# Graph update with residual and norm: who issues the row-by-row gathers, and what ScalarE's queue issues

## The chip, the cores and the metric

One NeuronCore of a Trainium2 chip runs the kernel. The metric is the device time of one execution in microseconds, as the median of several. TensorE is PE here, VectorE DVE, ScalarE ACT, GpSimd POOL, and SyncE SP.

## The reference

```python
src, dst = edge_indices.T                      # 25000 edges, sorted by dst
edge_input = concatenate([x[src], x[dst]], -1) # x: 100000 x 128, float32
h = relu(edge_input @ msg_w1 + msg_b1)
messages = segment_sum(h @ msg_w2 + msg_b2, dst, 100000)
u = relu(concatenate([x, messages], -1) @ upd_w1 + upd_b1)
y = x + u @ upd_w2 + upd_b2
out = (y - mean(y)) / sqrt(var(y) + 1e-5)      # each row of 128
```

## The kernel before

Nodes come in 49 groups of 2048 (`GROUPS`), 16 rows in a partition; edges in 49 groups of 512. Every node is computed as if it had no edges and its row is stored. For each edge group the rows `x[src]` and `x[dst]` are gathered, messages are summed along the sorted destinations by a scan, and the last edge of each destination gives the corrected row, which is scattered over the plain one. `step(t)` of each engine does the nodes of group t, the edges of group t-1, and what is left of groups before; there are 50 steps (`STEPS`), t = 0 to 49. The order inside a step is written out by hand for each engine, and engines meet at semaphores only.

- **PE**: `turn` (L440) transposes x, `node_pre` and `ends_pre` multiply with the first weights (L445 to L448), `rows_out` with the second (L480), `message` (L500) is the folded message product.
- **ACT**: copies transposed tiles (`copy_turned`, L585), does relus (`node_relu` L593, `edge_relu` L599, `ends_relu` L618), the message's bias (`message_bias`, L622), and normalises 15 of a step's 20 blocks (`ACT_RUNS`, L611): 0 to 10 and, with `last=True`, 11 to 14.
- **DVE**: the low parts (`low_part`, L697), residual and statistics (L713, L718), 5 of the 20 blocks (`DVE_RUNS`, L738), the scan (`sum_edges`, L757) and `edge_update` (L765).
- **POOL** does nothing but indirect DMAs, one for each column of 128 rows: in `gather_rows` (L923) 4 source and 4 destination columns for a group, in `scatter` (L949) 4 of output. Gathers run ahead in rings of 8 groups (`AHEAD`). Once it is past group `LATE` = 7, POOL scatters two groups after each second gathered one, so the last seven groups (27 columns) are scattered after all gathers. Before it scatters group g it waits for `dve_normed` of that group and for the store of nodes g+1; the last two groups also wait for the store of the last nodes (`z_stored`).
- **SP** issues everything else in one queue: for each step x of group t+3 (`load_x`, L285), each second step the flags of two groups (`load_same`, L292), and the store of nodes t-2 (`store`, L308), behind a wait for both engines that normalise it. Between them it fetches seven of the source columns row by row, in place of POOL (`BY_ROW`: groups 6, 12, ... 42, the last column): it loads the row numbers of 20 or 24 rows into registers (`load_numbers`, L311), and issues one DMA of 512 B for each row (`rows_by_row`, L318). The edges of the short last column, 40, are handled so too, and their outputs are stored by SP and ACT, 20 each (`scatter_last_rows`, L267).

The first step: SP loads six pieces of edge lists; DVE casts them (L827, L828), PE transposes them (`turn_lists`), DVE makes the index tables (L830 to L839), and only then come the first `low_part` and the first product.

```python
for t in range(STEPS + 2):
    ...
    gather_by_row(rows)
    if has_nodes(t - 2):
        normed(t - 2)
    rows = numbers_of(t + 1)
    if has_nodes(t - 2):
        store(t - 2)
```

## Time and profile before

| | us |
|---|---|
| median of 3 runs | 739.03 (738.48 to 739.15) |
| the profiled execution | 740.22 |
| its span, first to last instruction | 738.6 |
| granted TensorE clock, mean | 0.986 |
| PE / DVE / ACT / POOL busy, share of the span | 94% / 93% / 88% / 75% |
| DMA moved | 148.44 MB, 201 GB/s |

Busy time is the union of an engine's instructions. Instructions of DMA issue are not counted as busy, except POOL's indirect DMAs. POOL's 75% leaves out a pause of 0.3 us ahead of each DMA that the profile puts down to "issue". SP does no work that counts, so its load is read from the times of its issues alone.

### The profile page before, as it was taken

The numbers are of one execution on the slowest core, as the hardware profiler recorded it, in microseconds if no ns is written. First come the engines' busy times: TensorE is split into PE (matmuls) and PEld (weight loads), VectorE is DVE, ScalarE is ACT, GpSimd is POOL, SyncE is SP. The second block draws the span as 40 slices with busy tenths as digits, with TensorE's granted clock in tenths as the row PEclk, the third lists the DMA queues.
The fourth block names the chain that finished last, engine by engine and source line by source line (L and its number), as shares of the span: only waits on it lengthen the run. The fifth ranks groups of instructions, "written<-read, shape, count | busy, mean of one in ns | idle before, by whom it ended". The sixth has DMA issues, their size and how long they took to land. (4 is left out here: it accounts for less than half of the span.)

```text
span 738.6 us, 17776 instructions
## 1 busy us (share of the span) xinstructions
PE 697.9 (94%) x4521; PEld 581.6 (79%) x4521; DVE 686.0 (93%) x1507; ACT 652.9 (88%) x1429; POOL 557.0 (75%) x589
## 2 busy tenths in 40 slices
PE   1999999999999999999999999999999999999960
PEld 1788888888888888888888888888888888888840
DVE  4799999999999999999999999999999999999961
ACT  1699999999999999999999999999999999999971
POOL 6777777777777777777777777777777777777776
PEclk9999999999999999999999999999999999999995
DMA  5755675665665665675575666576476566563332
GB/s 157 250 171 178 203 260 183 226 231 192 219 230 185 229 225 179 215 244 180 195 251 194 206 228 205 167 253 222 165 241 221 177 233 234 169 239 115 130 137 99
DMA packets 43069, 148.44 MB, mean 201 GB/s; under 512 B 15275, under 2 KB 18030, under 8 KB 30425
## 3 DMA queue, kind: packets, MB, share of 16 engines
q1 hardware_dynamic: 22323, 110.88, 41.2%
q0 software_dynamic: 18496, 36.40, 18.1%
q8 instruction: 37, 0.61, 0.3%
q14 instruction: 65, 0.53, 0.2%
q10 hardware_dynamic: 2148, 0.02, 0.2%
HBM read 84.71 MB, written 64.25 MB: 202 GB/s over the span
## 5 line engine op out<-in xcount | busy, mean ns | idle before, releaser
L611 ACT ACTIVATE node_z<-node_z,shift,scale 128x128 f32<-128x128 f32 x735 | 303.3, 489 | 0.0
L949 POOL DMA_INDIRECT out<-edge_z,out_t x195 | 190.7, 978 | 60.0 <-issue 58.6
L923 POOL DMA_INDIRECT dst_x<-in_x,dst_t x187 | 177.3, 948 | 57.1 <-issue 54.6
L923 POOL DMA_INDIRECT src_x<-in_x,src_t x180 | 171.7, 954 | 54.9 <-issue 51.9
L480 PEld LDWEIGHTS out_ps<-w_out,node_u 128*128 128x128 f32 x1568 | 206.7, 192 | 6.8 <-ACT node_u L593 0.7
L480 PE MATMUL out_ps<-w_out,node_u 128*128 128x128 f32 x1568 | 206.8, 275 | 0.1
L718 DVE BATCH_NORM_STATS2 stats<-node_z 128x6 f32<-128x256 f32 x392 | 149.8, 424 | 1.8
L697 DVE TENSOR_TENSOR node_xT<-turned_ps,node_xT 128x512 fp32r<-128x512 f32 x196 | 134.5, 686 | 9.1 <-ACT node_xT L585 2.6
L593 ACT ACTIVATE node_u<-pre_ps,b_u 128x512 f32<-128x512 f32 x196 | 133.9, 683 | 4.2 <-PE pre_ps L448 4.0
L713 DVE TENSOR_TENSOR node_z<-out_ps,node_x 128x512 f32<-128x512 f32 x196 | 133.2, 680 | 2.3 <-PE out_ps L480 2.2
L585 ACT ACTIVATE node_xT<-turned_ps 128x512 fp32r<-128x512 f32 x196 | 115.1, 587 | 7.3 <-PE turned_ps L440 7.3
L440 PE MATMUL turned_ps<-ident,node_x 128*128 128x128 f32 x784 | 118.5, 274 | 0.0
L445 PE MATMUL pre_ps<-node_xT,upd_parts 128*128 128x512 f32 x196 | 114.2, 583 | 0.0
L440 PEld LDWEIGHTS turned_ps<-ident,node_x 128*128 128x128 f32 x784 | 97.2, 142 | 16.6 <-issue 0.2
L467 PE MATMUL out_ps<-b_parts,ones 128*128 128x512 bf16 x245 | 93.9, 383 | 0.0
L448 PE MATMUL pre_ps<-node_xT,upd_parts 128*128 128x512 f32 x196 | 82.8, 422 | 0.3 <-DVE node_xT L697 0.2
L446 PE MATMUL pre_ps<-node_xT,upd_parts 128*128 128x512 f32 x196 | 77.3, 394 | 0.0
L757 DVE TENSOR_TENSOR_SCAN summed<-same,summed,edge_ps 128x512 f32<-128x512 bf16 x48 | 60.6, 1262 | 3.3 <-ACT edge_ps L622 3.3
L599 ACT ACTIVATE edge_u<-edge_pre,b_u 128x512 f32<-128x512 f32 x49 | 35.5, 725 | 29.9 <-DVE edge_pre L765 29.3
L738 DVE TENSOR_SCALAR edge_z<-edge_z,scale,shift 128x128 f32<-128x128 f32 x196 | 59.8, 358 | 0.0
L480 PE MATMUL out_ps<-w_out,edge_u 128*128 128x128 f32 x392 | 52.0, 276 | 4.0 <-ACT edge_u L599 4.0
L448 PEld LDWEIGHTS pre_ps<-node_xT,upd_parts 128*128 128x128 f32 x196 | 37.0, 189 | 23.2 <-DVE node_xT L697 16.9
(97 smaller groups left out, 968.6 us busy)
## 6 DMA issues: line engine op xcount, KB each, us to landing
node_x<-in_x SPq DMA_DIRECT2D x49, 1024.0 KB
out<-node_z SPq DMA_DIRECT2D x48, 1024.0 KB
src_x<-in_x SPq DMA_DIRECT2D x936, 0.5 KB
same<-goes_on SPq DMA_DIRECT2D x24, 256.0 KB
out<-edge_z,out_t POOLq DMA_INDIRECT x195
dst_x<-in_x,dst_t POOLq DMA_INDIRECT x187
src_x<-in_x,src_t POOLq DMA_INDIRECT x180
out<-node_z SPq DMA_DIRECT2D x1, 832.0 KB
```

The lines of the kernel that those rows point to most:

```text
L440: c = pe.transpose(turned_ps[:, bank, j * P:(j + 1) * P], rows[:, q, first + j, :], ident[:, :])
L445: pe.matmul(to, weight[LOW], xT[:, HIGH, :], start=start, stop=False)
L448: return pe.matmul(to, weight[HIGH], xT[:, LOW, :], start=False, stop=stop)
L480: y = pe.matmul(out_ps[:, bank, j * P:(j + 1) * P], u[:, j * P:(j + 1) * P], w_out[:, :], start=False, stop=(j == QUAD - 1), skip_group_ch ...
L585: act.activation(to, turned_ps[:, place % 2, :], ACT.Copy).then_inc(turn_copied, 1)
L593: act.activation(node_u[:, k % 2, :], pre_ps[:, k % 2, :], ACT.Relu, bias=b_u[:, :]).then_inc(u_done, 1)
L611: scaled = act.activation(z, z, ACT.Identity, bias=shift[:, t % 2, b:b + 1], scale=scale[:, t % 2, b:b + 1])
L697: dve.tensor_tensor(to[:, LOW, :], turned_ps[:, place % 2, :], to[:, HIGH, :], ALU.subtract).then_inc(low_made, 1)
L713: dve.tensor_tensor(z, out_ps[:, place % 2, :].rearrange("p (j f) -> p j f", j=QUAD), rows, ALU.add).then_inc(z_done, 1)
L718: s = dve.bn_stats(stats[:, t % 2, b0 + j:b0 + j + 2, :].rearrange("p b s -> p (b s)"), z[:, j:j + 2, :].rearrange("p b f -> p f b"))
L923: pool.indirect_dma_start(to[:, j, :], None, x[:, :], bass.IndirectOffsetOnAxis(ap=index[:, c + j:c + j + 1], axis=0)).then_inc(done, 16)
L949: pool.indirect_dma_start(out[:, :], bass.IndirectOffsetOnAxis(ap=index[:, j:j + 1], axis=0), rows[:, j, :], None, bounds_check=N - 1, oob ...
```

## The change

- Eleven source columns instead of seven come row by row: the last column of groups 4, 8, ... 44, at 32 rows a step (four steps a column, with none left free between columns). POOL issues four indirect DMAs fewer.
- DVE makes byte offsets of the row numbers once (`list_at`, number times 512), and x and the output are addressed as bytes, so that a loaded number is the address. The register instruction ahead of each row's DMA is gone.
- ACT's queue, not SP's, issues the stores of nodes, x from group 3 on and the flags: the store behind `ends_relu`, x and flags behind `message_bias`. SP keeps the first loads, the rows and its half of the last stores.
- POOL scatters lumps of four groups (`LUMP`), starting later (`LATE` 9, `EDGE_RING` 14); the last nine groups are scattered behind all gathers. The first three groups' indices (`FIRST`), not two, come by direct loads.
- First step: PE transposes nodes 0 and 1 ahead of the lists, DVE casts the lists and makes the first low part ahead of the tables, and nine of twelve copies of the bias are dropped (the DMA repeats them).
- Last step: blocks 6 to 10 of the last nodes are normalised by DVE ahead of the scan, and 11 to 14 by ACT ahead of the last edge relu; before, ACT did all nine behind it.

```diff
-EDGE_RING = 10
-LATE = 7
+EDGE_RING = 14
+LATE = 9
+LUMP = 4
-FIRST = 2
-BY_ROW_STEPS = (24, 20, 24, 20, 20, 20)
-BY_ROW_LAST = 42
+FIRST = 3
+BY_ROW_STEPS = (32, 32, 32, 32)
+BY_ROW_FIRST, BY_ROW_LAST = 4, 44
...
+    x_bytes, out_bytes = (rows.rearrange("n f -> (n f)").bitcast(U8) for rows in (x, out))
...
             def rows_by_row(to, index, first, done):
                 for p, i in enumerate(index):
-                    sp.dma_start(to[first + p:first + p + 1, :], x[bass.ds(i, 1), :]).then_inc(done, 16)
+                    sp.dma_start(to[first + p:first + p + 1, :].bitcast(U8),
+                                 x_bytes[bass.ds(i, ROW)].rearrange("(a f) -> a f", a=1)).then_inc(done, 16)
...
+            sp.wait_ge(list_at_made, 2)
             rows = numbers_of(0)
-            for t in range(STEPS + 2):
-                if has_nodes(t + 3):
-                    load_x(t + 3)
-                if (t + 1) % 2 == 0 and 2 <= t + 1 < GROUPS:
-                    load_same(t + 1)
+            for t in range(STEPS):
                 gather_by_row(rows)
-                if has_nodes(t - 2):
-                    normed(t - 2)
                 rows = numbers_of(t + 1)
-                if has_nodes(t - 2):
-                    store(t - 2)
...
+            turn(0, 0)
+            turn(0, 1)
             turn_lists()
...
                 if edges:
                     ends_relu(t)
+                if has_nodes(t - 2):
+                    normed(t - 2)
+                    store(t - 2)
...
                 if edges:
                     message_bias(t)
+                if t == 0:
+                    act.wait_ge(goes_on_out, 16)
+                    load_same(0)
+                if has_nodes(t + 3):
+                    load_x(t + 3)
+                if (t + 1) % 2 == 0 and 2 <= t + 1 < GROUPS:
+                    load_same(t + 1)
                 if nodes:
                     node_relu(t, 3)
                 if has_nodes(t - 1):
                     normalise(t - 1, ACT_RUNS[1])
+                if t == GROUPS:
+                    normalise(GROUPS - 1, ACT_RUNS[3], last=True)
...
             edge_relu(GROUPS)
-            normalise(GROUPS - 1, ACT_RUNS[2])
-            normalise(GROUPS - 1, ACT_RUNS[3], last=True)
+            normed(GROUPS - 1)
+            store(GROUPS - 1)
             deviation(GROUPS)
...
                     normalise_first(t - 1)
+                    normalise(t - 1, ACT_RUNS[2])
                     normalise_second(t - 1)
...
-                for j in range(QUAD):
-                    c = dve.tensor_copy(b_split[:, k, j:j + 1, :], part)
-                c.then_inc(split_made, 1)
+                dve.tensor_copy(b_split[:, k:k + 1, :], part).then_inc(split_made, 1)
...
             weights_low_part(0, upd1_parts, w_upd1, upd1_in, 16)
+            cast_lists()
+            low_part(0, 0)
             make_tables()
+            make_list_at()
...
-                if g > LATE and (g - LATE) % 2 == 1:
-                    scatter_group(g - LATE - 1)
-                    scatter_group(g - LATE)
-            for g in range((GROUPS - LATE) // 2 * 2, GROUPS):
+                if g > LATE and (g - LATE) % LUMP == LUMP - 1:
+                    for k in range(g - LATE - LUMP + 1, g - LATE + 1):
+                        scatter_group(k)
+            for g in range((GROUPS - LATE) // LUMP * LUMP, GROUPS):
                 scatter_group(g)
```

ACT's queue in a step from the middle, before:

```order
L618 ACTIVATE edge_h<-edge_ps,b_h 128x512
L585 ACTIVATE node_xT<-turned_ps 128x512
L611 ACTIVATE node_z<-node_z,shift,scale 128x128 x4
L622 ACTIVATE edge_ps<-edge_ps,b_fold 128x512
L593 ACTIVATE node_u<-pre_ps,b_u 128x512
```

and with the change:

```order
L635 ACTIVATE edge_h<-edge_ps,b_h 128x512
L602 DMA out<-node_z 128x2048
L572 ACTIVATE node_xT<-turned_ps 128x512
L628 ACTIVATE node_z<-node_z,shift,scale 128x128 x4
L639 ACTIVATE edge_ps<-edge_ps,b_fold 128x512
L579 DMA node_x<-in_x 128x2048
L610 ACTIVATE node_u<-pre_ps,b_u 128x512
```

The store now stands between the edge relu and a copy, x (and each second step the flags, L586, behind it) between the message's bias and the node relu.

ACT's queue at the end of the program, before (L599 is the last edge relu):

```order
L622 ACTIVATE edge_ps<-edge_ps,b_fold 128x512
L611 ACTIVATE node_z<-node_z,shift,scale 128x128 x2
L599 ACTIVATE edge_u<-edge_pre,b_u 128x512
L611 ACTIVATE node_z<-node_z,shift,scale 128x128 x9
L605 ACTIVATE std<-stats,eps 128x4
```

and with the change (L616 is that relu, L628 the normalising):

```order
L639 ACTIVATE edge_ps<-edge_ps,b_fold 128x512
L628 ACTIVATE node_z<-node_z,shift,scale 128x128 x6
L616 ACTIVATE edge_u<-edge_pre,b_u 128x512
L602 DMA out<-node_z 128x2048
L622 ACTIVATE std<-stats,eps 128x4
```

The store of the last nodes stands behind the relu alone.

PE's start with the change (L494 and L495 transpose the lists, L424 the nodes, L429 to L432 are the first product); before, the eight L440 stood behind the lists:

```order
L424 MATMUL turned_ps<-ident,node_x 128x128 x8
L494 MATMUL edge_ps<-ident,list_rows_f 128x128
L495 MATMUL edge_ps<-ident,list_rows_f 128x68
L494 MATMUL edge_ps<-ident,list_rows_f 128x128
L495 MATMUL edge_ps<-ident,list_rows_f 128x68
L494 MATMUL edge_ps<-ident,list_rows_f 128x128
L495 MATMUL edge_ps<-ident,list_rows_f 128x68
L429 MATMUL pre_ps<-node_xT,upd_parts 128x512
```

The first product now follows the lists directly.

## Rows read from the trace of the kernel before

**Rows 1.** Windows view: us, busy us (instructions) of each engine, granted clock, DMA, GB/s.
```profile
304.00:318.00 14.00, 14.00 (x94) 11.71 (x93) 13.70 (x31) 13.13 (x30) 10.64 (x12) 1.00 0.55 187
```

**Rows 2.** The page, costliest groups, POOL: busy us, mean ns | idle before, releaser.
```profile
L949 POOL DMA_INDIRECT out<-edge_z,out_t x195 | 190.7, 978 | 60.0 <-issue 58.6
L923 POOL DMA_INDIRECT dst_x<-in_x,dst_t x187 | 177.3, 948 | 57.1 <-issue 54.6
```

**Rows 3.** Timeline of POOL's end: start us, us, instruction [idle before <-releaser].
```profile
725.86 0.97 POOL L949 DMA_INDIRECT out<-edge_z,out_t  x1 [0.30 <-issue]
727.66 0.97 POOL L949 DMA_INDIRECT out<-edge_z,out_t  x1 [0.83 <-DMA out<-node_z]
...
735.32 0.97 POOL L949 DMA_INDIRECT out<-edge_z,out_t  x1 [0.30 <-issue]
```

**Rows 4.** Timeline, the end of the other engines.
```profile
716.32 0.88 ACT L611 ACTIVATE node_z<-node_z,shift,scale 128x128 f32<-128x128 f32 x2
716.43 1.28 DVE L757 TENSOR_TENSOR_SCAN summed<-same,summed,edge_ps 128x512 f32<-128x512 bf16 x1 [3.30 <-ACT edge_ps L622]
...
718.52 0.72 ACT L599 ACTIVATE edge_u<-edge_pre,b_u 128x512 f32<-128x512 f32 x1 [1.32 <-DVE edge_pre L765]
719.15 3.55 ACT L611 ACTIVATE node_z<-node_z,shift,scale 128x128 f32<-128x128 f32 x9
...
722.73 0.33 SPq L308 DMA_DIRECT2D out<-node_z  x1
```

**Rows 5.** Timeline, one middle step.
```profile
305.70 0.69 ACT L618 ACTIVATE edge_h<-edge_ps,b_h 128x512 f32<-128x512 f32 x1 [0.28 <-PE edge_ps L448]
...
319.78 0.69 ACT L618 ACTIVATE edge_h<-edge_ps,b_h 128x512 f32<-128x512 f32 x1 [0.29 <-PE edge_ps L448]
...
320.37 0.59 ACT L585 ACTIVATE node_xT<-turned_ps 128x512 fp32r<-128x512 f32 x1
...
322.38 0.64 ACT L622 ACTIVATE edge_ps<-edge_ps,b_fold 128x512 f32<-128x512 f32 x1
...
322.95 0.68 ACT L593 ACTIVATE node_u<-pre_ps,b_u 128x512 f32<-128x512 f32 x1
...
324.02 1.05 PE L480 MATMUL out_ps<-w_out,node_u 128*128 128x128 f32 x8
```

**Rows 6.** Waits view: us in total, times, longest us.
```profile
ACT edge_u L599 <- DVE edge_pre L765: 29.3, 48, 1.3
```

**Rows 7.** Chain of waits, a piece on ACT: start us, us, what.
```profile
691.78 0.02 ACTq L592
...
692.32 0.54 ACT node_xT L585
```

**Rows 8.** By line: durations in ns, min/median/max, first and last start.
```profile
L308 SPq DMA_DIRECT2D out<-node_z x48: 332/374/381, 77.9 to 722.7; - x48
...
L285 SPq DMA_DIRECT2D node_x<-in_x x49: 333/365/1045, 4.7 to 650.7; - x49
...
L292 SPq DMA_DIRECT2D same<-goes_on x25: 323/456/1959, 25.4 to 676.8; - x25
```

**Rows 9.** By line and timeline: SP's rows of x, and its loads of numbers.
```profile
L318 SPq FUSED_REGOPS  x976: 37/37/51, 28.3 to 659.8; - x196
...
L311 SPq TENSOR_LOAD <-list_rows x46: 1380/1456/1797, 26.2 to 645.4; - x46
...
299.05 9.77 SPq L318 DMA_DIRECT2D src_x<-in_x  x24
```

**Rows 10.** By line: ACT's stores of single rows at the end, durations in ns.
```profile
L267 ACTq DMA_DIRECT2D out<-edge_z x20: 89/224/524, 727.0 to 734.6; - x20
```

**Rows 11.** Timeline of the first step: DVE and PE.
```profile
14.36 0.34 DVE L827 CAST list_rows_f<-list_rows 128x384 f32<-128x384 int32 x1
...
16.12 1.91 PE L440 MATMUL turned_ps<-ident,node_x 128*128 128x128 f32 x8
...
17.87 0.79 PE L445 MATMUL pre_ps<-node_xT,upd_parts 128*128 128x512 f32 x1
```

More of the change, by code:

```diff
@@ L255, in scattered_to, with last_numbers, scatter_last_rows @@
             return 16 * QUAD * (g // EDGE_RING + 1) - 16 * (g == GROUPS - 1)
-        def scatter_last_rows(eng, kind, first, n, done):
+        def last_numbers(eng, kind, first, n):
             eng.wait_ge(out_rows_made, 1)
-            c, g = COLS - 1, GROUPS - 1
+            c = COLS - 1
             _, index = nc.values_load_multi_w_load_instructions(
                 out_rows[c % P:c % P + 1, first:first + n], engines=[kind],
-                min_val=0, max_val=N - 1, skip_runtime_bounds_check_because="what lies outside of the output is skipped")
+                min_val=0, max_val=ROW * (N - 1), skip_runtime_bounds_check_because="what lies outside of the output is skipped")
+            return index
+        def scatter_last_rows(eng, index, first, done):
+            g = GROUPS - 1
             eng.wait_ge(dve_normed, g + 2)
@@ L285, in load_x @@
                 sp.dma_start(node_x[:, q], rows).then_inc(x_in[q], 16)
-            def load_same(g):
-                q, n = g % RING, min(2, GROUPS - g)
-                wait(sp, sum_done, g - RING + 2)
-                row = goes_on[EDGES * g:EDGES * (g + n)].rearrange("(a w) -> a w", a=1).partition_broadcast(P)
-                sp.dma_start(same[:, q:q + n, :].rearrange("p g w -> p (g w)"), row).then_inc(same_in[q // 2], 16)
-            def normed(t):
-                sp.wait_ge(act_normed, t + 1)
-                sp.wait_ge(dve_normed, t + 1)
-            def store(t):
-                q = t % RING
-                if t == 0:
-                    full = (NODES - SHORT) // ROWS
-                    for a, b in ((0, full // 8 * 8), (full // 8 * 8, full)):
-                        rows = out[a * ROWS:b * ROWS, :].rearrange("(p j) f -> p j f", j=ROWS)
-                        sp.dma_start(rows, node_z[a:b, q]).then_inc(z_stored[q], 16)
-                    return
-                rows = out[first_node(t):first_node(t) + NODES, :].rearrange("(p j) f -> p j f", j=ROWS)
-                sp.dma_start(rows, node_z[:, q]).then_inc(z_stored[q], 16)
             def load_numbers(c, what, first, n):
                 _, index = nc.values_load_multi_w_load_instructions(
-                    list_rows[c % P:c % P + 1, c // P, what, first:first + n], engines=[mybir.EngineType.SP],
-                    min_val=0, max_val=N - 1, skip_runtime_bounds_check_because="it is the number of a row of x")
+                    list_at[c % P:c % P + 1, c // P, what, first:first + n], engines=[mybir.EngineType.SP],
+                    min_val=0, max_val=ROW * (N - 1), skip_runtime_bounds_check_because="a row of x begins there")
                 return index
@@ L525, in step @@
                 nodes, edges = has_nodes(t), has_edges(t)
-                if nodes:
+                if nodes and t:
                     turn(t, 0)
@@ L529, in step @@
                     rows_out(t - 1, 3)
-                if nodes:
+                if nodes and t:
                     turn(t, 1)
@@ L585, in copy_turned, with load_x, load_same, normed @@
                 act.activation(to, turned_ps[:, place % 2, :], ACT.Copy).then_inc(turn_copied, 1)
+            def load_x(t):
+                q = t % RING
+                if t >= RING:
+                    act.wait_ge(z_done, out_place[t - RING, 3] + 1)
+                rows = x[first_node(t):first_node(t) + NODES, :].rearrange("(p j) f -> p j f", j=ROWS)
+                act.dma_start(node_x[:, q], rows).then_inc(x_in[q], 16)
+            def load_same(g):
+                q, n = g % RING, min(2, GROUPS - g)
+                wait(act, sum_done, g - RING + 2)
+                row = goes_on[EDGES * g:EDGES * (g + n)].rearrange("(a w) -> a w", a=1).partition_broadcast(P)
+                act.dma_start(same[:, q:q + n, :].rearrange("p g w -> p (g w)"), row).then_inc(same_in[q // 2], 16)
+            def normed(t):
+                act.wait_ge(act_normed, t + 1)
+                act.wait_ge(dve_normed, t + 1)
+            def store(t):
+                q = t % RING
+                if t == 0:
+                    full = (NODES - SHORT) // ROWS
+                    for a, b in ((0, full // 8 * 8), (full // 8 * 8, full)):
+                        rows = out[a * ROWS:b * ROWS, :].rearrange("(p j) f -> p j f", j=ROWS)
+                        act.dma_start(rows, node_z[a:b, q]).then_inc(z_stored[q], 16)
+                    return
+                rows = out[first_node(t):first_node(t) + NODES, :].rearrange("(p j) f -> p j f", j=ROWS)
+                act.dma_start(rows, node_z[:, q]).then_inc(z_stored[q], 16)
             def node_relu(t, k):
@@ L768, in step @@
                 nodes, edges = has_nodes(t), has_edges(t)
-                if nodes:
+                if nodes and t:
                     low_part(t, 0)
```

45 lines of the change are left out of this document (29 added, 16 removed).

## The prediction

> **What bounds the kernel.** I read first how busy each engine is in a stretch from the middle. In 14.00 us PE is busy 14.00, DVE 13.70, ACT 13.13 and POOL 10.64 [rows 1]; from one edge relu to the next is 14.08 us [rows 5]. So PE and DVE set the step, with little left on ACT. POOL looks free, but its groups in the page show a pause of 0.3 us ahead of every indirect DMA, put down to "issue" [rows 2]: a gather costs 948 ns and that pause, 1.25 us, a scatter 978 and the pause, 1.28 us. There are 383 gathers (L923, the 16 by the first index tables among them) and 195 scatters: 479 + 249 = 728 us, the whole span of 738.6 but for the start. Hence the second view, POOL's end: it scatters without a hole up to 725.86, waits 0.83 us instead of 0.30 for the store of the last nodes, and issues seven more, the last ending at 736.29 [rows 3]. The reader is to see **two chains that end together**: POOL's own work (only 0.53 us of waiting in it), and the compute chain: last edge relu, nine blocks normalised by ACT from 719.15 on, store issued at 722.73 [rows 4], landing, seven scatters. From the issue of that store to POOL's end it is 13.56 us. A change must shorten both.
>
> **The change, part by part.**
>
> *POOL.* Four gathers fewer: 4 x 1.25 = 5.0 us. The wait of 0.53 goes if the store comes earlier. POOL's end by its own work: 736.3 - 5.5 = **730.8**. The lumps change the order alone. With gathers ahead of scatters for longer, the last gather ends near 4 + 379 x 1.25 + 144 x 1.28 = 662 us, some 45 us before its step, so none is late; groups 36 to 48, 51 columns, follow, and need stores of a step or more before, except the last two.
>
> *The end of the compute chain.* Before, the store waits for nine blocks behind the relu of 718.52. Now DVE takes five of them ahead of the scan, where it sat idle for 3.30 us (ACT's nine took 3.55, so five have room), and ACT does four behind the two of 716.32, ending near 717.2 + 4 x 0.39 = 718.8 [rows 4]. The relu starts then instead of at 718.52, and the store goes out near 719.1 instead of 722.73: **-3.6 us**.
>
> *The start.* The first product starts at 17.87, right behind eight transposes of 1.91 us, which now stand ahead of the lists, in PE's wait for them [rows 11]: -1.9 us. The casts start at 14.36; nine dropped copies of the bias could bring them forward by about a microsecond, but nothing shows that the lists have landed by then, so I count nothing; two new DVE instructions for the offsets, 0.34 each as the casts, stand ahead of the second low part and have cover. Bounds: 0 (another load of step 0 is late next) and 2.9; I take **-1.9**, the row itself. The third pair of index loads, ACT's first DMAs, costs about a microsecond in which ACT waits for weights anyway.
>
> Compute chain: 736.3 - 3.6 - 1.9 = **730.8**, the same as POOL's. So whatever the 49 steps now cost more comes on top.
>
> *ACT's issues.* This is the term that decides. A store takes 0.37 us to issue, x 0.37, flags 0.46, every second step [rows 8]: 0.97 us a step, 47 us in all. The trace has no large DMA on ACT beside its compute, so its price is bounded from both sides: nothing, if covered, and all of it. For cover: the chain of waits shows a semaphore instruction of L592, that of a node relu, at 691.78, while the copy that stands ahead of that relu in the queue starts only at 692.32 [rows 7]. So ACT's sequencer is ahead of its engine. The store has the 0.59 us from the relu's start at 319.78 to the copy at 320.37; 0.37 and two waits fit in. X has the 0.57 from the bias at 322.38 to the node relu at 322.95; x with flags, 0.83 and a gap, is 0.3 over, each second step. PE first needs that relu's result at 324.02, 0.39 us after its end [rows 5], and ACT then waits 29.3 us in 48 steps, 0.61 each, for DVE [rows 6]. Both take up the 0.3. By the rows nothing lies on the path; as x has taken up to 1.05 and flags up to 1.96 us [rows 8], I take 0.02 us a step, **+1.0 us**.
>
> *SP's rows.* 24 rows take 9.77 us, 0.415 each, with a register instruction of 0.037 us and its gap in each [rows 9]. That goes: 0.33 to 0.38 are left. 32 of them are 10.6 to 12.2 us, and a load of numbers is 1.38 to 1.80: 12.0 to 14.0 a part against 14.08 a step. SP has no other work then, and needs no room: nothing on the path.
>
> The Trainium skill ("DMA: Bandwidth & Descriptors", rules for kernel authors) says to coalesce small transfers, since under 64 KB one pays mostly overhead, which speaks against 512 B rows; by it the column would cost SP 128 overheads. It does, and the rows of SP say that they are paid on a queue for which nobody waits.
>
> **Sum:** 0.53 + 5.0 off POOL, 3.6 + 1.9 off compute, 1.0 on: the span goes from 738.6 to 734.1. The profiled execution took 740.2, 1.2 above the median of 739.0; I take the same 4.5 off the median: **734.5 us**. A measurement can tell about 0.2% from no change, 1.5 us.
>
> **The rivals.**
>
> *Collisions on ACT.* SP now issues rows nearly without pause while ACT issues its own. The only stretch where both did shows one of ACT's issues at 524 ns against a median of 224 [rows 10]: 0.30 us more. If that comes to 0.1 us a step that nothing covers, it is 4.9 us, not 1.0: 738.4. The Trainium skill ("Perfetto Trace Analysis", DMA Instruction, HWDGE) has a lock of one descriptor generator for which a sequencer waits; that 524 agrees with it. For: the load with flags is already over its cover. Against: 0.61 us a step of slack behind it.
>
> *ACT issues only when its engine is empty (the slower side).* If a DMA starts when the instruction before has ended, and the next ACTIVATE only after it, the copy of 320.37 starts at 320.47 + 0.37 + a gap, 0.55 us late, and DVE, full at 13.70 of 14.00, gets its input late; the node relu then is 1.1 us late, and PE, which had 0.39 to spare, waits 0.7. It decides from 5.5 / 49 = 0.11 us a step on. At 0.7 us a step it is 34 us: 773 less the 5.5 of the start and end, 768. Against it stands the row of L592 alone, which is a wait and not a DMA.
>
> *Rows stay dear (slower too, and the change not doing what it says).* If a row of 512 single bytes costs what 128 words did, 0.415, a part is 13.3 + 1.5 = 14.8 us. SP's first row is at 28.3 now [rows 9], and near 22 with less ahead of it; 44 parts are then done at 673. The relu of 319.78 is step 21's, so step 45's is near 657.5, and its transposes of source rows some 6 us before: 22 us of stalls, some 757. It decides from 0.39 a row on.
>
> *No change.* POOL's DMAs, 574 of them, grow by 10 ns through the busier queues: 5.7 us, which eats the gain: 739 to 740.
>
> **How the numbers follow.** Forecast, both chains at 730.8 and a small tax: 0.60, 733 to 736. Collisions: 0.14, 736 to 739.5, mostly still faster. Empty engine: 0.10. Dear rows: 0.06. POOL slower: 0.05. What is left, 0.05, lies on both sides. Predicted time 734.5. The lower end is POOL's own work without any tax, 733.5, and an indirect DMA that is a little cheaper: 732.5; the upper takes in the collisions and the case of no change: 739.5. The slower cases, 0.16, are left out. Faster: 0.60 + 0.11 + 0.03 = 0.74; the same: 0.08; slower: 0.10 + 0.06 + 0.02 = 0.18.
>
> **What would show it.** Right: 574 indirect DMAs at 1.25 and 1.28, POOL's end near 731 to 732 without a wait over 1 us, the last store issued near 717 to 718, the first product near 16.0, 14.1 us between edge relus, SP's 32 rows in under 12.3 us, and ACT's wait for DVE ahead of L616 smaller by a third at most. Wrong: a step of 14.2 us or more, with ACT's wait for DVE gone, is the second rival; SP rows at 0.41 and PE waiting for `src_by_row` the third; POOL's pause over 0.3 the fourth; a first product still near 17.9 would say that the start was bound by something else.

## The result and the profile after

The changed kernel took 736.62 us (median of 22 runs, 736.09 to 740.38), the kernel before 738.88 (22 runs, 738.23 to 740.56): 2.3 us less. The ratio, 0.9974 with a 95% interval of 0.9968 to 0.9981, goes by the means (737.0 and 739.0 us) and says 1.9 us, 1.4 to 2.4. The time is inside the forecast range, but the gain is half of the 4.5 us forecast or a little less. The profiled execution took 736.34 us with a span of 734.7; that of before had 740.22 and 738.6. The pair of profiles so differs by 3.9 us, the medians by 2.3: the execution profiled before was 1.3 above the median of its kernel.

GpSimd's end after, in the timeline (start us, us, instruction, idle before it), answers to [rows 3]:

```profile
713.90 0.98 POOL L992 DMA_INDIRECT out<-edge_z,out_t  x1 [0.30 <-issue]
718.38 0.97 POOL L992 DMA_INDIRECT out<-edge_z,out_t  x1 [3.50 <-issue]
...
731.17 0.97 POOL L992 DMA_INDIRECT out<-edge_z,out_t  x1 [0.30 <-issue]
```

There are 574 indirect DMAs, the last ending at 732.14, and one hole: 3.50 us instead of 0.30 ahead of the last eleven. "issue" hides its cause, since the wait ends in a load and a branch on GpSimd's own sequencer. Eleven from the end is group 46 (four scatters each for 46 and 47, three for 48), and group 46 waits for the store of nodes 47. The end of the other engines, in the timeline, answers to [rows 4]:

```profile
712.58 0.69 ACT L635 ACTIVATE edge_h<-edge_ps,b_h 128x512 f32<-128x512 f32 x1 [0.30 <-PE edge_ps L432]
712.64 0.34 ACTq L602 DMA_DIRECT2D out<-node_z  x1
...
715.28 2.40 ACT L628 ACTIVATE node_z<-node_z,shift,scale 128x128 f32<-128x128 f32 x6
717.59 0.71 ACT L616 ACTIVATE edge_u<-edge_pre,b_u 128x512 f32<-128x512 f32 x1
717.71 0.34 ACTq L602 DMA_DIRECT2D out<-node_z  x1
```

The store of nodes 47 is issued at 712.64, and GpSimd's next scatter starts 5.74 us later. The Trainium skill ("Perfetto Trace Analysis", DMA Instruction, HWDGE) says that such a record holds the issuing and not the movement of the data. The rows agree: the record takes 0.34 us for 1 MB, while the one who needs the data goes on 5.74 us after its start. The store of nodes 48 goes out at 717.71, 5.02 earlier than before, and group 47, which needs it, starts at 723.48 with no more than the 0.30.

That this could happen stood in the trace of before, in two rows of the timeline that I had not read:

```profile
712.16 0.33 SPq L308 DMA_DIRECT2D out<-node_z  x1
...
721.94 0.97 POOL L949 DMA_INDIRECT out<-edge_z,out_t  x1 [0.30 <-issue]
```

The second is group 46's first scatter (725.86 of [rows 3] is its fourth, 727.66 the first of group 47), the first the store of nodes 47. 712.16 + 5.74 = 717.90: GpSimd had 4.0 us of slack there, less than the 5.5 that I took off its work.

The two profiles differ in one thing more, which no edit made. A stretch of the last step, before and then after (windows view: us, busy us of PE, PEld, DVE, ACT, POOL, granted clock, DMA, GB/s):

```profile
710.50:714.00 3.50, 2.93 (x6) 1.82 (x6) 2.59 (x9) 2.01 (x6) 2.86 (x3) 0.51 0.39 149
```

```profile
710.50:714.00 3.50, 2.42 (x9) 1.49 (x9) 3.47 (x13) 3.20 (x9) 2.59 (x4) 1.00 0.28 108
```

Before, TensorE's granted clock was at its lower level here, 0.50, from 710.55 to 713.97; in the 4.5 us ahead PE had been busy for 2.03 us, and after the change for the same 2.03 without a fall. The products of the last edges took 0.63 us each instead of 0.40, and from the last scan but one to the last it was 12.75 us instead of 11.55. So 1.2 of the 5.02 us by which the last store came earlier are the clock of the profiled execution of before.

The middle of the kernel: windows of 304 to 318 us as in [rows 1], and ScalarE's wait for VectorE as in [rows 6]:

```profile
304.00:318.00 14.00, 13.88 (x92) 11.70 (x93) 13.69 (x31) 13.12 (x30) 10.65 (x12) 1.00 0.59 201
```

```profile
ACT edge_u L616 <- DVE edge_pre L796: 22.5, 45, 1.1
```

The load on every engine is the same, and ScalarE's slack behind its node relu went from 29.3 to 22.5 us, a quarter less. How its queue issues, in a middle step of the timeline, answers to [rows 5]:

```profile
319.31 0.69 ACT L635 ACTIVATE edge_h<-edge_ps,b_h 128x512 f32<-128x512 f32 x1 [0.30 <-PE edge_ps L432]
319.37 0.34 ACTq L602 DMA_DIRECT2D out<-node_z  x1
320.11 0.60 ACT L572 ACTIVATE node_xT<-turned_ps 128x512 fp32r<-128x512 f32 x1
...
321.72 0.34 ACTq L579 DMA_DIRECT2D node_x<-in_x  x1
321.76 0.48 ACT L628 ACTIVATE node_z<-node_z,shift,scale 128x128 f32<-128x128 f32 x1
322.10 0.58 ACTq L586 DMA_DIRECT2D same<-goes_on  x1
322.14 0.64 ACT L639 ACTIVATE edge_ps<-edge_ps,b_fold 128x512 f32<-128x512 f32 x1
322.79 0.69 ACT L610 ACTIVATE node_u<-pre_ps,b_u 128x512 f32<-128x512 f32 x1
```

Every issue runs beside an ACTIVATE. X is even issued before the bias behind which it stands has started (321.72 against 322.14), so the sequencer is an instruction ahead and x and flags have two ACTIVATEs as cover. By line (min/median/max in ns, first and last start), answering to [rows 8, 9]:

```profile
L579 ACTq DMA_DIRECT2D node_x<-in_x x46: 334/339/947, 25.1 to 660.4; - x46
```

```profile
L309 SPq DMA_DIRECT2D src_x<-in_x x1448: 221/222/1976, 24.1 to 658.5; - x181
```

```profile
L302 SPq TENSOR_LOAD <-list_at x48: 1447/2177/3205, 21.9 to 668.6; - x48
```

SyncE's rows start 0.315 us apart where nothing holds them up (median over all), its load of 32 numbers takes 2.18, and from its first load to its last there are 646.7 / 47 = 13.8 us a part, of a step of 14.09: rows are in time, with 0.3 us to spare.

The start, TensorE's second three products, before and then after; [rows 11] have the first:

```profile
20.02 0.78 PE L445 MATMUL pre_ps<-node_xT,upd_parts 128*128 128x512 f32 x1
20.59 0.61 PE L446 MATMUL pre_ps<-node_xT,upd_parts 128*128 128x512 f32 x1
21.02 0.42 PE L448 MATMUL pre_ps<-node_xT,upd_parts 128*128 128x512 f32 x1
```

```profile
15.78 0.78 PE L429 MATMUL pre_ps<-node_xT,upd_parts 128*128 128x512 f32 x1
...
17.91 0.78 PE L429 MATMUL pre_ps<-node_xT,upd_parts 128*128 128x512 f32 x1
18.48 0.63 PE L430 MATMUL pre_ps<-node_xT,upd_parts 128*128 128x512 f32 x1
18.91 0.63 PE L432 MATMUL pre_ps<-node_xT,upd_parts 128*128 128x512 f32 x1
```

The first product came 2.09 us earlier, the first scan only 1.35 (39.71 against 41.06).

### The profile page after: what moved, and what is told of

Its sections match the earlier page's. It is cut to its first block and busy times, and to the rows that moved or that the text cites. A ratio compares the mean times of both kernels' runs of the same rounds, so it can differ in the third digit from the quotient of the medians.

```text
span 734.7 us, 17699 instructions
## 1 busy us (share of the span) xinstructions
PE 694.7 (95%) x4440; PEld 580.0 (79%) x4521; DVE 686.8 (93%) x1506; ACT 653.2 (89%) x1424; POOL 551.4 (75%) x585
## 5 line engine op out<-in xcount | busy, mean ns | idle before, releaser
L628 ACT ACTIVATE node_z<-node_z,shift,scale 128x128 f32<-128x128 f32 x730 | 300.7, 486 | 0.0
L966 POOL DMA_INDIRECT dst_x<-in_x,dst_t x183 | 173.4, 947 | 55.8 <-issue 54.9
L966 POOL DMA_INDIRECT src_x<-in_x,src_t x172 | 163.6, 951 | 52.5 <-issue 49.4
L610 ACT ACTIVATE node_u<-pre_ps,b_u 128x512 f32<-128x512 f32 x196 | 134.0, 683 | 11.9 <-PE pre_ps L432 8.0
L424 PE MATMUL turned_ps<-ident,node_x 128*128 128x128 f32 x784 | 118.5, 274 | 4.3 <-DMA node_x<-in_x 4.3
L429 PE MATMUL pre_ps<-node_xT,upd_parts 128*128 128x512 f32 x196 | 115.1, 587 | 0.0
L424 PEld LDWEIGHTS turned_ps<-ident,node_x 128*128 128x128 f32 x784 | 97.3, 142 | 21.3 <-issue 4.6
L432 PE MATMUL pre_ps<-node_xT,upd_parts 128*128 128x512 f32 x196 | 82.7, 422 | 0.6 <-DVE node_xT L728 0.5
L451 PE MATMUL out_ps<-b_parts,ones 128*128 128x512 bf16 x164 | 63.1, 385 | 0.0
L616 ACT ACTIVATE edge_u<-edge_pre,b_u 128x512 f32<-128x512 f32 x49 | 35.5, 724 | 22.8 <-DVE edge_pre L796 22.5
L432 PEld LDWEIGHTS pre_ps<-node_xT,upd_parts 128*128 128x128 f32 x196 | 37.0, 189 | 22.9 <-DVE node_xT L728 15.8
```

Of the source, the lines that this page charges most:

```text
L424: c = pe.transpose(turned_ps[:, bank, j * P:(j + 1) * P], rows[:, q, first + j, :], ident[:, :])
L429: pe.matmul(to, weight[LOW], xT[:, HIGH, :], start=start, stop=False)
L432: return pe.matmul(to, weight[HIGH], xT[:, LOW, :], start=False, stop=stop)
L610: act.activation(node_u[:, k % 2, :], pre_ps[:, k % 2, :], ACT.Relu, bias=b_u[:, :]).then_inc(u_done, 1)
L628: scaled = act.activation(z, z, ACT.Identity, bias=shift[:, t % 2, b:b + 1], scale=scale[:, t % 2, b:b + 1])
L966: pool.indirect_dma_start(to[:, j, :], None, x[:, :], bass.IndirectOffsetOnAxis(ap=index[:, c + j:c + j + 1], axis=0)).then_inc(done, 16)
```

## The experiments

Medians of 4 to 11 runs (22 for the change), beside runs of the kernel before on the same chip; "against before" is the difference of these two medians. The ratio and its interval go by the means. An interval spans some 1 us to either side, and the median of the kernel before was 738.79, 738.88, 739.32 or 739.59, by the chip; so differences between rows of less than a microsecond are read from the traces, of which there is one a kernel.

| kernel | us | against before | ratio, 95% interval |
|---|---|---|---|
| the change | 736.62 | -2.3 | 0.9974 [0.9968, 0.9981] |
| near_first | 735.74 | -3.1 | 0.9955 [0.9941, 0.9969] |
| seven_columns | 737.42 | -1.4 | 0.9974 [0.9965, 0.9984] |
| old_start | 738.11 | -0.7 | 0.9985 [0.9976, 0.9994] |
| old_tail | 740.06 | +1.3 | 1.0012 [1.0003, 1.0021] |
| columns_alone | 740.49 | +1.6 | 1.0019 [1.0010, 1.0028] |
| act_issues_alone | 739.58 | +0.3 | 1.0004 [0.9990, 1.0018] |
| sp_issues | 795.29 | +56.0 | 1.0754 [1.0739, 1.0769] |
| word_rows | 836.14 | +96.8 | 1.1314 [1.1287, 1.1341] |
| store0_late | 736.31 | -2.6 | 0.9963 [0.9950, 0.9976] |
| lumps_of_two | 735.33 | -4.0 | 0.9949 [0.9935, 0.9963] |
| ring_of_fourteen | 735.72 | -3.2 | 0.9957 [0.9944, 0.9969] |
| two_lumps_rest_kept | 736.63 | -3.0 | 0.9959 [0.9945, 0.9973] |
| four_lumps_two_first | 735.00 | -4.6 | 0.9947 [0.9933, 0.9960] |
| all_good | 734.81 | -4.1 | 0.9945 [0.9932, 0.9957] |
| no_near | 735.68 | -3.9 | 0.9940 [0.9927, 0.9954] |

**What sets the end.** Does the wait before group 46 bind, or GpSimd's work? near_first shortens what lies between landing and scatter:

```diff
+                is_near = near(g) if g < CHECKED else None
                 pool.wait_ge(dve_normed, g + 2)
...
-                with pool.If(near(g)):
+                with pool.If(is_near):
```

> The changed kernel, with the number that decides between scattering and skipping (the load of far) read by GpSimd ahead of its waits for the group's edges and nodes, and not behind them. Theory T: the end is the landing of the store of nodes 47 (716.63 in the profile of the change), 1.75 us until GpSimd's first scatter of group 46, and 14.0 us for the last eleven scatters; the load and what stands around it are 0.65 to 0.9 us of the 1.75. Then the time falls by 0.6 to 0.9 us, and group 46's first scatter starts 1.0 to 1.2 us after the landing. Rival P: GpSimd's own count of 574 DMAs sets the end and the wait before group 46 hides in it; then the time is the same within 0.1 us.

```profile
717.79 0.97 POOL L992 DMA_INDIRECT out<-edge_z,out_t  x1 [3.19 <-issue]
```

The store was issued at 712.37 and the scatter came 5.42 us later instead of 5.74: 0.3 us, half of the least that I took the load for. The rest of the 0.9 in the medians is a start 0.26 earlier and within the intervals. Theory T had the direction right, not the size.

seven_columns gives GpSimd its four gathers back:

```diff
+    BY_ROW = [g for g in BY_ROW if g <= 28]
```

> The changed kernel with by-row gathers for the first seven of its eleven columns of rows (groups 4 to 28); the other four gathers go back to GpSimd, which then has 578 DMAs, as before the change. GpSimd's work grows by 4 x 1.25 = 5.0 us. Theory T: GpSimd has 3.2 us of slack at group 46, whose scatters wait for the store of nodes 47; so only 5.0 - 3.2 = 1.8 us shows (1.5 to 2.1). Rival P: GpSimd's own work sets the end, and all 5.0 us shows.

```profile
717.71 0.97 POOL L993 DMA_INDIRECT out<-edge_z,out_t  x1 [0.30 <-issue]
718.99 0.97 POOL L993 DMA_INDIRECT out<-edge_z,out_t  x1 [0.31 <-issue]
```

Group 46 now starts at 718.99 without a wait, so here GpSimd binds, and its end is at 732.73, 0.6 us later than in the change. Without its wait GpSimd would have been at group 46 at 715.18 in the change, so in these two profiles the four gathers are 3.8 us of work, of which the slack of 3.2 takes the most. The medians say 0.8, and by the means the two ratios, both 0.9974, don't tell the kernels apart. That is neither 5.0 nor 1.8: of the 5.0 us that the four columns took from GpSimd, under 1 reached the end.

**The start and the end of the compute chain.** old_start puts the first step back, old_tail the last:

```diff
-                if nodes and t:
+                if nodes:
                     turn(t, 0)
...
-            turn(0, 0)
-            turn(0, 1)
             turn_lists()
...
             cast_lists()
-            low_part(0, 0)
             make_tables()
```

> The changed kernel with the first step in the order of before: the weights' turns of group 0 and its low part of products stand where the other groups have them. Theory T: the whole compute chain starts 1.35 us later (scan of step 1 at 41.06 instead of 39.71) and the end follows it: slower by 1.0 to 1.4 us. Rival P (GpSimd sets the end, and its last groups wait for nothing): 0, within 0.1 us, up to a start that is 3.2 us later.

```diff
-                if t == GROUPS:
-                    normalise(GROUPS - 1, ACT_RUNS[3], last=True)
...
             edge_relu(GROUPS)
+            normalise(GROUPS - 1, ACT_RUNS[2])
+            normalise(GROUPS - 1, ACT_RUNS[3], last=True)
             normed(GROUPS - 1)
...
                     normalise_first(t - 1)
-                    normalise(t - 1, ACT_RUNS[2])
```

> The changed kernel with the last step in the order of before: ScalarE's parts of the last nodes' normalisation stand behind its last edge ReLU, and VectorE's part goes back. The store of nodes 47 is not touched, that of nodes 48 is: it lands at about 725 us instead of 721.6. Theory T with both stores counted: GpSimd reaches group 47 at 723.5 in the change, and would wait for the late store until about 726.2: slower by 2 to 3 us. Rival: only the store of nodes 47 decides at the end and what follows is covered: 0, within 0.3 us.

old_start: the first scan comes at 40.82 (+1.1), the store of nodes 47 at 714.39 (+1.75), the hole before group 46 is 5.77 us, the time +1.5: the compute chain sets the end, through that hole. Some 0.5 us of the 1.75 are not the start: in this profile the granted clock fell to 0.50 at 712.83, in the midst of the last edges' products. old_tail, the timeline of GpSimd:

```profile
718.71 0.97 POOL L990 DMA_INDIRECT out<-edge_z,out_t  x1 [4.16 <-issue]
...
727.98 0.97 POOL L990 DMA_INDIRECT out<-edge_z,out_t  x1 [4.48 <-issue]
```

A second hole, before group 47; the store of nodes 48 goes out at 721.85. +3.4 us, above the 2 to 3 expected, since from that store to the scatter it was 6.1 us. Both stores bind where they are late.

columns_alone is the change with old_start, old_tail and lumps of two together (LUMP 2, LATE 7, EDGE_RING 10, FIRST 2):

> The eleven columns by row and ScalarE's issuing, without the other parts: lumps of two, and the first and the last step in the order of before. GpSimd has 574 DMAs, four fewer than the kernel before. Theory T: the four gathers saved are lost again in the waits for the stores of nodes 47 and 48: GpSimd waits before groups 46 and 47, and the sum of the single edits (736.6 + 1.5 for the start + 3.4 for the tail - 1.3 for the lumps) gives 740.2: 739.3 to 741.0, no faster than the kernel before (738.9). Rival P, the sum of GpSimd's work sets the end: 738.9 - 5.0 = 733.9.

```profile
719.68 0.97 POOL L987 DMA_INDIRECT out<-edge_z,out_t  x1 [4.11 <-issue]
...
727.80 0.97 POOL L987 DMA_INDIRECT out<-edge_z,out_t  x1 [3.33 <-DMA out<-node_z]
```

740.49, as the single edits add up to (740.2), and slower than before: four DMAs fewer on GpSimd, and at its end 7.4 us idle, ahead of groups 46 and 47, for the stores of nodes 47 and 48. With the old ends the columns gave nothing (739.58 us in act_issues_alone, 740.49 here), with the new ones 0.8 (737.42 to 736.62). As sizes these two differences are weak: each is within the spread between chips, the first scan came 1.5 us later here than in act_issues_alone (41.21, 39.69), and the pairs differ in more than the columns (byte offsets there, LUMP and FIRST between the pairs). The holes are what carries the argument.

**What lets SyncE carry eleven columns.** act_issues_alone moves nothing but the issues, in the kernel before. sp_issues moves them back, in the changed one. Both shift the same lines:

```diff
                 if edges:
                     ends_relu(t)
+                if has_nodes(t - 2):
+                    normed(t - 2)
+                    store(t - 2)
...
+                if has_nodes(t + 3):
+                    load_x(t + 3)
+                if (t + 1) % 2 == 0 and 2 <= t + 1 < GROUPS:
+                    load_same(t + 1)
```

> The kernel before, with one part of the change alone: ScalarE's queue issues x, the flags and the nodes' stores instead of SyncE's. Theory T: in the profile of the change the second step was 0.7 us longer than before (the two issues of the first nodes' store stand ahead of a copy that TensorE waits for) and the others 0.02 us longer; carried over to the kernel before, step 2 goes from 14.59 to about 15.3, the middle step from 14.07 to 14.09, and the store of nodes 48, which GpSimd waits for before, comes 1.0 to 1.6 us later: the time rises by 1.0 to 1.6 us. Rival Q: ScalarE's queue issues for nothing and the longer steps of the change come from the rows of its SyncE: then 0, within 0.3 us.

> The changed kernel with x, the flags and the nodes' stores issued by SyncE's queue again, in the places they had before; the eleven columns stay. SyncE's part is then 32 x 0.314 of rows, 2.15 of the load of their numbers and about 1.0 of the other issues, 13.2 us, under a step of 14.07. Theory T: step 2 falls back to about 14.6 us and the middle step to 14.07, so the store of nodes 47 lands about 1.6 us earlier; GpSimd still waits for it before group 46 (3.2 us of slack), and the time falls by 1.2 to 1.7 us. Rival Q: the longer steps come from the rows, and nothing changes; or SyncE's part comes out over 14.09 us, rows come late, and the time rises by more than 3 us.

act_issues_alone: 0.3 us, inside its interval. Step 2 grew from 14.59 to 15.04, the middle step stayed at 14.07 (T's 0.02 us is not there), and the first scan came at 39.69. sp_issues: theory T had the price of SyncE's part wrong; only the rival's last half-sentence allowed for it. By line, and what VectorE and PE waited for:

```profile
L325 SPq TENSOR_LOAD <-list_at x48: 1386/2110/2274, 24.0 to 737.3; - x48
```

```profile
DVE node_z L735 <- DMA out<-node_z: 59.6, 38, 3.3
```

```profile
PE edge_ps L465 <- DVE src_xT L719: 32.0, 31, 2.5
```

713.3 / 47 = 15.2 us a part instead of 13.2. I had left out that single row issues take long: 57.8 us above the median of 228 ns in its 1488 rows, 1.2 a part; near 304 us two rows right behind the issue of x took 0.80 and 1.07. The rest of the 2.0 is not accounted for. What stalls the steps is less the rows than what stands behind them in the queue: nearly every step up to the last row is longer than 14.1 us, and VectorE waits 59.6 us in all for stores of nodes, whose buffers it needs again; PE's wait follows from VectorE's. So ScalarE's issuing is worth nothing by itself and 58 us as what the eleven columns stand on.

word_rows puts the register instruction back:

```diff
-                    sp.dma_start(to[first + p:first + p + 1, :].bitcast(U8),
-                                 x_bytes[bass.ds(i, ROW)].rearrange("(a f) -> a f", a=1)).then_inc(done, 16)
+                    sp.dma_start(to[first + p:first + p + 1, :], x[bass.ds(i, 1), :]).then_inc(done, 16)
```

> The changed kernel with its rows addressed by their number, as before, so that a register operation stands in each row's address, and not by the byte at which they begin. Theory T (a row issued this way keeps its 0.41 us of before): SyncE's part is 32 x 0.41 + 1.4 to 2.15 = 14.5 to 15.3 us, above the step of 14.09; over 44 parts less one part of lead the rows stall the steps by some 5 to 40 us, and the time comes out between 742 and 777 us. Rival: the spacing of rows is set by the transfer or the queue and not by the register operation; then rows stay at 0.31 us and the time stays at 736.6 within 0.3 us.

```profile
L302 SPq TENSOR_LOAD <-list_rows x48: 1447/2178/4276, 22.0 to 781.7; - x48
```

```profile
ACT src_xT L571 <- PE turned_ps L423: 78.8, 11, 10.0
```

Rows start 0.402 us apart; 759.7 / 47 = 16.2 us a part, 2.1 over the step, and every fourth step, where a column falls due, is 3.8 to 11.9 us longer, 99.7 us in all. That is T's mechanism; the size is beyond its 777. The granted clock fell to 0.50 in each of these stalls (mean 0.942), and what that adds was not separated.

**What the chain loses in the steps.** store0_late moves the two issues of the first nodes' store behind step 2's last node relu:

```diff
-                if has_nodes(t - 2):
+                if t != 2 and has_nodes(t - 2):
...
                     node_relu(t, 3)
+                if t == 2:
+                    normed(0)
+                    store(0)
```

> The changed kernel with the two DMAs of the first nodes' store issued by ScalarE at the end of step 2 and not ahead of the copy of the last quarter of nodes. Theory T: step 2, 15.29 us in the change and 15.04 in the kernel before with ScalarE's issuing, loses the 0.35 to 0.45 us by which that copy is late, and falls to about 14.85; the store of nodes 47 lands as much earlier, and the time falls by 0.3 to 0.5 us. Rival: step 2's length comes from elsewhere (the x or flags that it waits for), and stays at 15.3: 0, within 0.2 us.

In the change, the timeline of step 2:

```profile
50.94 0.69 ACT L635 ACTIVATE edge_h<-edge_ps,b_h 128x512 f32<-128x512 f32 x1 [0.29 <-PE edge_ps L432]
51.00 0.87 ACTq L599 DMA_DIRECT2D out<-node_z  x2
51.97 0.60 ACT L572 ACTIVATE node_xT<-turned_ps 128x512 fp32r<-128x512 f32 x1 [0.35 <-issue]
```

0.87 us of issuing is more than the relu covers. Moved, step 2 is 14.84 instead of 15.29, as T said; the time, -0.3, is within its interval.

lumps_of_two puts four numbers back:

```diff
-EDGE_RING = 14
-LATE = 9
+EDGE_RING = 10
+LATE = 7
-LUMP = 4
+LUMP = 2
-FIRST = 3
+FIRST = 2
```

> The changed kernel with GpSimd's order in lumps of two groups as before (its gathers and scatters change places more often, the ring of edge outputs is as long as before, and the first steps' lead is that of before). Theory T: GpSimd's sum of work stays the same, within 1 us, and its end is set by the wait for the store of nodes 47: the same time, within 0.3 us. Rival: a change from gather to scatter costs GpSimd something, or the shorter lateness makes it wait for edges in the middle of the kernel; then it is slower by 1 us or more, with idle times of GpSimd over 1 us in the middle.

It gained, which neither theory had: -1.3 us in the medians, with a middle step of 14.073 instead of 14.093.

ring_of_fourteen is lumps_of_two with EDGE_RING 14:

> The kernel with lumps of two (735.33 us against 736.62 of the changed kernel; its middle step is 14.073 us, that of the changed kernel 14.093), with its ring of edge outputs 14 long again, as the change made it, of which lumps of two need only 10. Theory T2: the middle step's 0.02 us comes from the four edge buffers more, which move the other tiles in the on-chip memory; then the middle step is 14.09 again, and the time 0.5 to 1.0 us above that of lumps of two. Rival L: it comes from GpSimd's order in lumps of four; then the step stays at 14.07 and the time at that of lumps of two, within 0.3 us.

Its middle step is 14.072, so theory T2 fell. Rival L put the step down to the lumps; the next two runs try that.

two_lumps_rest_kept and four_lumps_two_first are the change with one number each put back:

```diff
-LUMP = 4
+LUMP = 2
```

> The changed kernel with lumps of two groups alone; lateness 9, the ring of 14 and the three pairs of direct indices stay. Theory L (lumps): the middle step is 14.07 us and the time 735.3 to 735.9. Theory F (the third pair): step 14.09 and 736.6, within 0.4 us.

```diff
-FIRST = 3
+FIRST = 2
```

> The changed kernel with the indices of two groups loaded directly, as before, and not of three; lumps of four, lateness and ring as in the change. Theory F (the third pair of index loads costs the start, and moves GpSimd so that the step is longer): the middle step is 14.07 us and the time 735.3 to 735.9. Theory L (the order in lumps of four costs it): the middle step stays at 14.09 and the time at 736.6, within 0.4 us.

The scans of steps 2 to 49 by line, first and last start: the change, two_lumps_rest_kept, four_lumps_two_first.

```profile
L788 DVE TENSOR_TENSOR_SCAN summed<-same,summed,edge_ps x48: 1258/1262/1279, 55.0 to 715.4; 128x512 f32<-128x512 bf16 x48
```

```profile
L788 DVE TENSOR_TENSOR_SCAN summed<-same,summed,edge_ps x48: 1251/1264/1279, 55.4 to 715.7; 128x512 f32<-128x512 bf16 x48
```

```profile
L788 DVE TENSOR_TENSOR_SCAN summed<-same,summed,edge_ps x48: 1257/1262/1280, 54.5 to 714.0; 128x512 f32<-128x512 bf16 x48
```

From the first to the last of them it is 660.4, 660.3 and 659.5 us: with the third pair of directly loaded indices the steps take 0.8 us more (in hundredths, steps 3 to 48 take 648.82, 648.70 and 648.00), and lumps make no difference. With FIRST 2 the middle step is 14.074 and the time 735.00; the first of these scans comes 0.5 us earlier, too. Over all kernels, the seven with FIRST 3 whose rows were in time have 14.093 to 14.096, the eight with FIRST 2 (the kernel before among them) 14.072 to 14.086. The sums of steps 3 to 48 overlap, though: 648.5 to 648.9 us with FIRST 3, 647.7 to 648.9 with FIRST 2, where all_good is the highest. So the link is likely and its size uncertain. Why is open: it makes two tiles 12 columns wide instead of 8 and adds two DMAs at the start, which touch nothing in the middle.

**Candidates.** all_good has lumps of two (with FIRST 2), near_first, store0_late, and the store of nodes 47 ahead of the last ends relu; no_near is the same without near_first's edit.

```diff
+                if t == GROUPS:
+                    normed(t - 2)
+                    store(t - 2)
                 if edges:
                     ends_relu(t)
```

> A candidate for the fastest: the changed kernel with lumps of two and a ring of ten, the load of far ahead of GpSimd's waits, the first nodes' store at the end of step 2, and the store of nodes 47 issued ahead of the last edge ReLU of ScalarE (it was issued 0.3 us after the normalisation that it waits for). Theory T: lumps of two (735.33) less 0.3 for the restart, 0.3 to 0.5 for step 2 and 0.3 for the store: 734.2 to 734.5, with GpSimd's wait before group 46 down from 1.7 to about 0.7 us. Rival P: GpSimd has no more slack to give, and the time stays at 735.3 within 0.3 us.

> The candidate (734.81 us) without its edit on GpSimd, the load of far ahead of the waits. Theory N (that edit lengthened the middle step from 14.073 to 14.086, 0.6 us in all, and gave 0.3 at the end): step 14.07 and the time 734.2 to 734.6. Rival (the steps scatter by themselves, and the edit gives its 0.3 us): 735.0 to 735.3.

734.81 and 735.68 us: all_good is 0.3 above theory T's range, its wait before group 46 1.4 us instead of 0.7. Both beat the changed kernel, all_good has the lowest median, and neither can be told from four_lumps_two_first. no_near's step is 14.075 and that of all_good 14.086, as theory N said; its time is not the 734.2 to 734.6 that N gave, but that settles nothing: two of its five runs took 734.5, and in the profiled one, 736.13, the granted clock was 0.50 from 710.12 to 716.94 and the last step took 13.38 us instead of all_good's 11.73. Theory N stays open.

## Why the prediction was half right

*GpSimd's work*: 574 DMAs at 1.25 and 1.28, as forecast. Without its hole it would have ended at 732.14 - 3.2 = 728.9, not 730.8: besides the gathers, a pause of the first steps was 0.5 shorter (1.41 us from start to start, before 1.93) and DMAs of both kinds some 3 ns.

*The step that failed* is the sentence that groups 36 to 48 "need stores of a step or more before, except the last two". Group 46 is not one of the last two and needs nodes 47, whose store goes out 1.3 us before GpSimd starts its last scatter of group 45. I had followed the one store that bound before (nodes 48) and made only that one earlier; nodes 47 got none of the tail's 3.6 us. GpSimd's gain was capped at the 4.0 us of slack that two rows showed, and beyond that it followed the compute chain. GpSimd would have reached group 46 at 715.18, 6.8 us earlier than before, and the store went out 0.5 later (712.64 against 712.16): 6.8 - 4.0 + 0.5 is the wait of 3.2 us, with the end at 732.14 instead of 730.8 (+1.3). near_first, seven_columns and old_start show it. Part of the later store is the change itself, a term that I had at nothing: ScalarE's queue issues it behind the ends relu, 1.84 us after the first product of the last source rows, where SyncE before and all_good, which puts it ahead of that relu, have 1.50.

*The end of the compute chain*: the mechanism was right, and that the number is near is luck. The store went out at 717.71, where 722.73 - 3.6 - 1.9 + 1.0 gave 718.2. The traces have 4.0 for the tail, 1.35 for the start, 1.5 of longer steps and 1.2 of the clock: 722.73 - 4.0 - 1.35 + 1.5 - 1.2. The longer steps ate the whole gain of the start, and the clock, which I had not read, made up for it. The tail is worth 3.4 us in the time (old_tail).

*The start*: mis-sized. The row said 2.1 us for the first product, and 1.9 was taken; the first scan gained 1.35, and over all kernels (thirteen with the new order, four with the old) 1.0. The products that came earlier ran at 0.63 us where later ones take 0.40: before, five of the first six were slow, after the change all six, in act_issues_alone one. 0.63 us is also what such a product takes where the granted clock reads 0.50 (711 to 713 us of before); at the start it reads 1.00, so the rows show the rate and not its reason.

*ACT's issues*: +1.0 was charged; steps 3 to 48 became 0.8 us longer and step 2 another 0.7, but mostly not by this. In the middle the issues cost nothing (act_issues_alone 14.07); the 0.02 us a step goes with the third pair of index loads, which I had costed at nothing on the ground of its place in the first step. What ScalarE's issuing does cost, 0.45 of step 2's 0.7 us, I had not listed. Of my rivals, "only when the engine is empty" is refuted by x issued ahead of a bias, and "collisions" by the middle step: the 524 ns at the end, longest x 947, all covered.

*SP's rows*: 13.8 us a part in a band of 12.0 to 14.0, nearly at its upper end. "SP has no other work then, and needs no room" was luckier than it sounded: 1.4 us more in a part is 58 us more. "Rows stay dear" was right as a mechanism and far too cheap at 757: 836, with 16.2 us a part where I had 14.8 (the load of numbers is 2.18 and not 1.5, long issues come on top). The rule on small transfers that the prediction took from the Trainium skill ("DMA: Bandwidth & Descriptors", rules for kernel authors) was not tried, since no run coalesces rows; what the issuing of single rows costs does not show in the time as long as SyncE's part stays under the step (13.8 us), and does at 15.2 and 16.2.

*The reference*: of the 2.2 us that are missing in the medians, the spans account for 0.6 (734.7 against 734.1). The rest lies in taking "the same 4.5 off the median". Part of what made the profiled execution of before long is not fixed in the kernel: the longer pause, a first scan at 41.06 (act_issues_alone has the same first step and 39.69), and the fall of the granted clock in the last step. Of the fifteen profiles whose rows were in time, four have such a fall (before, act_issues_alone, old_start, no_near) and a last step of 12.5 to 13.4 us, the other eleven have none and 11.5 to 11.7; columns_alone, with the old tail, is one of these, so the old tail does not bring it by itself. What does is open. Without it the store of nodes 48 would have gone out near 721.5 before, an estimate (722.73 - 1.2), and GpSimd would not have waited 0.53 us for it: that term, and "two chains that end together", belong to this execution. It is not a rare one: of 59 executions of the kernel before, timed beside the experiments, the 37 with a mean granted clock up to 0.987 have a median of 739.4 us, the other 22 one of 738.7. A gain summed against one long execution was in part a gain over chance.

## What to carry to other kernels

When work is taken from an engine, list what it waits for in the stretch behind, with the slack of each wait, not only the wait that ends last now; the smallest slack caps the gain. Here two rows, 712.16 and 721.94, held the answer. Parts of a change that each measure as nothing or a loss can be what the others need: measure them with and without each other. Before a gain is summed against one profile, read the granted clock along its critical stretch: here 1.2 us of a chain were the clock. And an edit at the start that is "covered" can still go with a middle step 0.02 us longer, some 0.8 us after 48 steps, so compare the length of the middle step to the hundredth.

## What the runs showed of the hardware

- ScalarE's queue issues 1 MB in 0.34 us (median; longest 0.95) beside running ACTIVATEs, an instruction ahead of them, at no cost to a step of 14.07 us.
- Single row issues of SyncE stretch up to 2 us (longest 1.98, in the change). The sum above the median over all rows: 10 us in 976 rows before, 44 with ScalarE's queue issuing as well, 71 in 1488 in the change, 58 with SyncE alone at 0.32 us a row. What does it was not tried.
- From the issue of a 1 MB store to the first scatter that needs it: 4.9 us before (group 47), 5.7 in the change with a load and a branch between (group 46), 6.1 once in old_tail.
- A load of 32 numbers into SyncE's registers took 2.18 us where one of 20 or 24 took 1.46.
- TensorE's granted clock fell to 0.50 for 3.4 us in the last step of before, and a 128x512 product took 0.63 us there instead of 0.40; the last step grew by 1.2 us. columns_alone, with the last step in the same order, had no such fall and 11.56 us.
- Reading GpSimd's wait: its load and branch are hidden behind running DMAs as long as it doesn't wait (the pause stays 0.30) and cost only when it does (0.3 us in near_first).
